# Routed experts in pairs for one chunk of tokens, 512-column products, router on raw logits, output weights scaled in a step of their own

**Trace summary.** How to read it: one execution, slowest core, us unless ns; L and a number is a source line. 1 busy time by engine, 2 the same in 40 slices (tenths; PEclk the granted TensorE clock), 3 DMA queues, 4 the chain that set the end, 5 groups by cost and what they waited for, 6 DMA issues and landing times.

```text
span 136.5 us, 3350 instructions; the slowest of 8 cores (133.7 to 136.5 us)
## 1 busy us (share of the span) xinstructions
PE 125.0 (92%) x1144; PEld 91.9 (67%) x1144; DVE 106.7 (78%) x357; ACT 87.2 (64%) x200; POOL 44.3 (32%) x72
## 2 busy tenths in 40 slices
PE   6998998879999999999999699798898999999992
PEld 2343554546469999989974247344455799999991
DVE  3457988985669999899899990789754899879951
ACT  4012299949956885387843859851789777636940
POOL 3143292794130050126103242344532475220000
PEclk9999999999999999999999959999999999999999
DMA  3669800000000000000000000000000000001001
GB/s 103 154 178 255 290 28 7 0 0 5 0 0 5 2 0 0 7 0 0 0 0 5 0 2 5 0 0 0 0 5 5 5 0 0 0 0 43 2 0 38
DMA packets 1968, 3.91 MB, mean 29 GB/s; under 512 B 160, under 2 KB 1184, under 8 KB 1952
## 3 DMA queue, kind: packets, MB, share of 16 engines
q1 hardware_dynamic: 1664, 3.09, 7.8%
q10 hardware_dynamic: 288, 0.61, 2.1%
HBM read 3.44 MB, written 0.26 MB: 27 GB/s over the span
## 4 chain that ended last, share of the span: by engine, by line
PE 70%; DVE 19%; ACT 5%; issue 4%; DVEq 0%
PE psum L677 12%; PE psum L511 9%; PE psum L605 8%; PE psum L657 7%; PE psum L659 6%; PE psum L658 6%; PE psum L667 6%; DVE qs L991 5%; PE psum L542 3%; PE psum L536 3%; ACT probs L751 2%; PE psum L592 2%; PE psum L616 2%; PE psum L572 2%; PE psum L635 2%
## 5 line engine op out<-in xcount | busy, mean ns | idle before, releaser
L751 ACT ACTIVATE probs<-psum 128x1024 f32<-128x1024 f32 x32 | 30.9, 1034 | 5.4 <-PE psum L592 5.3
L511 PE MATMUL psum<-warm 128*128 128x512 bf16 x80 | 24.7, 429 | 3.9 <-DVE qs L991 1.8
L772 ACT ACTIVATE probs<-psum,half_gates 128x128 f32<-128x128 f32 x72 | 21.6, 371 | 9.6 <-DVE half_squares L1142 4.8
L657 PE MATMUL psum<-w_hi,x_hi 128*128 128x256 f32 x72 | 22.3, 310 | 0.0
L1170 DVE SCALAR_TENSOR_TENSOR probs<-probs,half_squares,psum 128x128 f32<-128x128 f32 x72 | 20.8, 342 | 0.3
L991 DVE TENSOR_REDUCE qs<-psum 128x4 fp32r<-128x1024 f32 x16 | 19.0, 1220 | 1.7 <-PE psum L572 1.6
L659 PE MATMUL psum<-w_hi,x_lo 128*128 128x256 f32 x72 | 20.1, 280 | 0.0
L658 PE MATMUL psum<-w_lo,x_hi 128*128 128x256 f32 x72 | 20.1, 279 | 0.0
L677 PE MATMUL psum<-w,probs 128*128 128x128 f32 x144 | 19.9, 276 | 0.0
L814 POOL TENSOR_TENSOR rstd<-vare,minus_half 128x2 f32<-128x2 f32 x8 | 5.7, 708 | 41.2 <-DVE vare L923 41.2
L677 PEld LDWEIGHTS psum<-w,probs 128*128 128x128 f32 x144 | 17.9, 191 | 0.0
(11 more groups left out here) (119 smaller groups left out, 206.8 us busy)
## 6 DMA issues: line engine op xcount, KB each, us to landing
w<-in_w SPq DMA_DIRECT2D x3, 576.0 KB, 7.1
late<-in_late SPq DMA_DIRECT2D x1, 776.0 KB, 9.5
small<-in_small ACTq DMA_DIRECT2D x1, 344.0 KB, 5.0
front<-in_front ACTq DMA_DIRECT2D x1, 256.0 KB, 3.9
x<-in_x SPq DMA_DIRECT2D x2, 128.0 KB, 4.7
out<-x SPq DMA_DIRECT2D x2, 128.0 KB, 2.0
```

Of the source, the lines that this page charges most:

```text
L511: pe.matmul(banks(step)[:, 0:512], warm[:, 0:P], warm[:], start=True, stop=True)
L657: pe.matmul(to_c, x_hi_c, hi, start=True, stop=False)
L751: act.activation(probs[s][:, 2 * (g % 4):2 * (g % 4) + 2, :, :].rearrange("p j c s -> p (j c s)"), banks(("scores", layer, s, g // 2), g % ...
L772: ins = act.activation(to[:, c, :], of[:, c, :], ACT.Tanh, scale=half_gates[s][:, c, e:e + 1])
```

**Timings so far.**

| what | value |
|---|---|
| time, median of 3 runs | 138.27 us (138.19 to 138.29) |
| the profiled execution's own time | 138.32 us |
| its span, slowest of 8 cores | 136.5 us (133.7 to 136.5 over the cores) |
| PE busy | 125.0 us, 92% of the span |
| DVE busy | 106.7 us, 78% |
| ACT busy | 87.2 us, 64% |
| POOL busy | 44.3 us, 32% |
| products of `up` (L657, L658, L659), 128x256 | 22.3, 20.1 and 20.1 us, 72 each |
| products on the zero tile (L511) | 24.7 us, 80 |
| `lg_keep` (L1069), 8 instructions | 1.4 us |

**Computes.**

```python
def _L0_ffn_ref(x, gate_w, w1, w2, w3, w1s, w2s, w3s):
    xt = x.reshape(bs * slen, dim)
    logits = xt @ gate_w.T
    scores = jax.nn.softmax(logits.astype(jnp.float32), axis=1).astype(x.dtype)
    top_scores, sel = jax.lax.top_k(scores, TOP_K)
    ...
    routed_in = xt[token_idx] * top_scores_sorted[:, None]
    out_routed = jnp.zeros_like(routed_in)
    for e in range(NUM_EXPERTS):
        m = (eid == e)[:, None]
        xe = jnp.where(m, routed_in, 0.0)
        h = jax.nn.silu(xe @ w1[e]) * (xe @ w3[e])
        out_routed = out_routed + jnp.where(m, h @ w2[e], 0.0)
    hs = jax.nn.silu(xt @ w1s[0]) * (xt @ w3s[0])
    out = hs @ w2s[0]
    out = out.at[token_idx].add(out_routed)
    return out.reshape(bs, slen, dim)
...
x = x + _L0_attn_a_ref(_layernorm(x, axis=-1), ...)
x = x + _L0_ffn_ref(_layernorm(x, axis=-1), ...)
x = x + _L0_attn_b_ref(_layernorm(x, axis=-1), ...)   # ends in attn @ Wo.T
x = x + _L0_ffn_ref(_layernorm(x, axis=-1), ...)
```

**Change tried.**

- `cells(u)` maps a unit to two (chunk, expert) pairs: unit 0 is the shared expert on both chunks; units 1 to 8 are two neighbouring routed experts on one chunk. The units' number, their PSUM (one bank of 512 columns) and all later steps of a unit keep their sizes.
- `up` of units 1 to 8 makes three 512-column products where it made six of 256 columns.
- `lg_keep`, which copied the logits from PSUM scaled by rstd, is dropped: the maxima, the shift and the indices read the raw logits in PSUM, and the exponential takes rstd as its scale, as two instructions in place of one.
- The scaling of B's output weights leaves the second `w_high` step for a step `wo_scale`.
- PLAN and ROOM have new numbers for nearly every step; IDLE holds 46 products where it held 68. `wo_scale` stands at 32.11, `w_high` at 21.41 and 25.60 (19.04 and 22.74 before).

```diff
+def cells(u):
+
+    if u == 0:
+        return [(0, 0), (1, 0)]
+    return [((u - 1) % CHUNKS, 1 + 2 * ((u - 1) // CHUNKS) + n) for n in range(2)]
 
 
...
@@ -650,10 +657,15 @@
                     to = claim(("up", layer, s, e))
                     pe.wait_ge(w_lo_ready, 2)
                     pe.wait_ge(*xlo_sb.upto(layer, s))
-                    hi, lo = (w[:, e, :, :].rearrange("p i d -> p (i d)") for w in (w13_hi, w13_lo))
-                    for c in range(CHUNKS):
+                    if e == 0:
+                        chunks, width = range(CHUNKS), 1
+                    else:
+                        chunks, width = (cells(e)[0][0],), 2
+                    first = cells(e)[0][1]
+                    hi, lo = (w[:, first:first + width, :, :].rearrange("p e i d -> p (e i d)") for w in (w13_hi, w13_lo))
+                    for n, c in enumerate(chunks):
                         x_hi_c, x_lo_c = (of[s][:, c * P:(c + 1) * P] for of in (x_hi, x_lo))
-                        to_c = to[:, c * 2 * P:(c + 1) * 2 * P]
+                        to_c = to[:, n * 2 * P:(n + width) * 2 * P]
                         pe.matmul(to_c, x_hi_c, hi, start=True, stop=False)
                         pe.matmul(to_c, x_hi_c, lo, start=False, stop=False)
                         ins = pe.matmul(to_c, x_lo_c, hi, start=False, stop=True)
...
                     pe.wait_ge(*ht_sb.upto(layer, s, e + 1))
-                    for c in range(CHUNKS):
-                        ins = pe.matmul(to[:, c * P:(c + 1) * P], hid_t[s][:, e % RING, c * P:(c + 1) * P], w2[:, e, :],
-                                        start=(e == 0 and c == 0), stop=(e == NE - 1 and c == CHUNKS - 1),
-                                        skip_group_check=True)
+                    for n, (c, expert) in enumerate(cells(e)):
+                        ins = pe.matmul(to[:, c * P:(c + 1) * P], hid_t[s][:, e % RING, n * P:(n + 1) * P], w2[:, expert, :],
+                                        start=(e == 0 and n == 0), stop=(e == NE - 1 and n == 1), skip_group_check=True)
                     ins.then_inc(y_mm.of(s), 1)
 
...
 
                 def gate_exp(layer, s, i):
                     act.wait_ge(*shift_sb.upto(layer, s))
-                    act.activation(power[s][:], shifted[s][:], ACT.Exp).then_inc(pow_sb.of(s), 1)
+                    act.wait_ge(*rstd_sb.upto(layer, s, 1))
+                    for c in range(CHUNKS):
+                        ins = act.activation(power[s][:, c, :], shifted[s][:, c, :], ACT.Exp, scale=rstd[s][:, c:c + 1])
+                    ins.then_inc(pow_sb.of(s), 1)
 
                 def tanh(layer, s, e):
 
@@ -768,8 +782,8 @@
 
                         act.wait_ge(*u_sb.upto(layer, s, e - RING + 1))
                     act.wait_ge(*(gates_sb if e else rstd_sb).upto(layer, s))
-                    for c in range(CHUNKS):
-                        ins = act.activation(to[:, c, :], of[:, c, :], ACT.Tanh, scale=half_gates[s][:, c, e:e + 1])
+                    for n, (c, expert) in enumerate(cells(e)):
+                        ins = act.activation(to[:, n, :], of[:, n, :], ACT.Tanh, scale=half_gates[s][:, c, expert:expert + 1])
                     ins.then_inc(th_sb.of(s), 1)
 
                 def hid_keep(layer, s, e):
...
-                def lg_keep(layer, s, i):
+                def logits_of(layer, s):
+                    return banks(("logits", layer, s, 0))[:, 0:CHUNKS * E].rearrange("p (c e) -> p c e", e=E)
+
+                def tops(layer, s, i):
+
                     dve.wait_ge(*lg_mm.upto(layer, s))
-                    of = banks(("logits", layer, s, 0))[:, 0:CHUNKS * E].rearrange("p (c e) -> p c e", e=E)
-                    dve.wait_ge(*rstd_sb.upto(layer, s, 1))
-                    for c in range(CHUNKS):
-                        ins = dve.tensor_scalar(lg[s][:, c, :], of[:, c, :], rstd[s][:, c:c + 1], None, ALU.mult)
-                    ins.then_inc(lg_sb.of(s), 1)
-
-                def tops(layer, s, i):
-
-                    dve.wait_ge(*lg_sb.upto(layer, s, 1))
-                    for c in range(CHUNKS):
-                        ins = dve.max(top[s][:, c, :], lg[s][:, c, :])
-                    ins.then_inc(lg_sb.of(s), 1)
+                    for c in range(CHUNKS):
+                        ins = dve.max(top[s][:, c, :], logits_of(layer, s)[:, c, :])
+                    ins.then_inc(top_sb.of(s), 1)
 
                 def shifted_of(layer, s, i):
 
-                    dve.wait_ge(*lg_sb.upto(layer, s, 2))
-                    dve.tensor_tensor(shifted[s][:], lg[s][:], top[s][:, :, 0:1].broadcast_to([P, CHUNKS, E]),
+                    dve.wait_ge(*top_sb.upto(layer, s))
+                    dve.tensor_tensor(shifted[s][:], logits_of(layer, s), top[s][:, :, 0:1].broadcast_to([P, CHUNKS, E]),
                                       ALU.subtract).then_inc(shift_sb.of(s), 1)
 
                 def index_of(layer, s, i):
 
-                    dve.wait_ge(*lg_sb.upto(layer, s, 2))
-                    for c in range(CHUNKS):
-                        ins = dve.max_index(index[s][:, c, :], top[s][:, c, :], lg[s][:, c, :])
+                    dve.wait_ge(*top_sb.upto(layer, s))
+                    for c in range(CHUNKS):
+                        ins = dve.max_index(index[s][:, c, :], top[s][:, c, :], logits_of(layer, s)[:, c, :])
                     ins.then_inc(idx_sb.of(s), 1)
 
                 def picks(layer, s, i):
...
@@ -1202,10 +1211,12 @@
 
                     dve.wait_ge(loaded[("w1", "w3")[n]], 16)
                     dve.tensor_copy(w13_hi[:, :, n, :], (w1, w3)[n]).then_inc(w_hi_ready, 1)
-                    if n == 1:
-                        dve.wait_ge(loaded["late"], 16)
-                        dve.tensor_scalar(wout["B"], wout["B"], 4 * (1.0 - LAMBDA_INIT), None, ALU.mult
-                                          ).then_inc(wo_ready, 1)
+
+                def wo_scale(layer, s, i):
+
+                    dve.wait_ge(loaded["late"], 16)
+                    dve.tensor_scalar(wout["B"], wout["B"], 4 * (1.0 - LAMBDA_INIT), None, ALU.mult
+                                      ).then_inc(wo_ready, 1)
 
                 def lam(layer, s, i):
                     dve.wait_ge(lam_ready, 1)
```

```diff
 IDLE = {
-    ("x_turn", "A", 0, 0): 11, ("project", "A", 0, 0): 1, ("x_turn", "A", 1, 0): 1, ("project", "A", 1, 0): 9,
-    ("k_turn", "A", 0, 0): 2, ("q_turn", "A", 0, 0): 3, ("scores", "A", 0, 0): 5, ("q_turn", "A", 0, 1): 4,
-    ("q_turn", "A", 1, 0): 1, ("values", "A", 1, 1): 1, ("maxima", "B", 0, 1): 2, ("x_turn", "B", 1, 0): 2,
-    ("project", "B", 1, 0): 3, ("maxima", "B", 0, 3): 2, ("scores", "B", 0, 1): 1, ("k_turn", "B", 1, 0): 1,
-    ("q_turn", "B", 1, 0): 2, ("maxima", "B", 1, 0): 1, ("values", "B", 0, 2): 1, ("o_turn", "B", 0, 1): 1,
-    ("m_turn", "B", 1, 0): 5, ("scores", "B", 1, 0): 3, ("a_turn", "B", 0, 0): 3, ("m_turn", "B", 1, 1): 1,
-    ("o_turn", "B", 1, 0): 2,
+    ("x_turn", "A", 0, 0): 3, ("project", "A", 0, 0): 2, ("x_turn", "A", 1, 0): 4, ("project", "A", 1, 0): 3,
+    ("project", "A", 1, 1): 2, ("k_turn", "A", 0, 0): 1, ("k_turn", "A", 0, 1): 3, ("q_turn", "A", 0, 1): 2,
+    ("scores", "A", 0, 1): 4, ("values", "A", 0, 1): 1, ("values", "A", 1, 1): 2, ("k_turn", "B", 0, 1): 3,
+    ("x_turn", "B", 1, 0): 2, ("scores", "B", 0, 0): 1, ("maxima", "B", 0, 3): 2, ("q_turn", "B", 1, 1): 2,
+    ("k_turn", "B", 1, 1): 1, ("o_turn", "B", 0, 1): 1, ("m_turn", "B", 1, 0): 1, ("scores", "B", 1, 0): 4,
+    ("a_turn", "B", 0, 0): 2,
 }
+
+
```

More of the change, by code:

```diff
@@ L66 @@
[L66 to L95, removed]
@@ L96 @@
-        "at_keep": ((28.84,), (38.54,)),
-        "out_project": ((29.84,), (39.05,)),
-        "residual": ((30.49,), (39.82,)),
+        "stats": ((4.80,), (6.70,)),
+        "aggregate": ((5.33,), (8.11,)),
+        "guard": ((5.66,), (9.36,)),
+        "rstd": ((6.12,), (9.82,)),
+        "norm": ((5.73,), (9.43,)),
+        "x_turn": ((6.30,), (10.00,)),
+        "xt_keep": ((6.72,), (10.59,)),
+        "project": ((7.21, 7.85), (11.07, 12.15)),
+        "qkv_keep": ((8.30, 8.83), (12.47, 13.00)),
@@ new lines @@
+        "fill_q": ((0.60,), (17.60,)),
+        "identity_copy": ((5.53,), ()),
+        "fill_k": ((6.77,), (14.71,)),
+        "scales": ((7.12,), ()),
+        "shifts": ((9.82,), (18.72,)),
+        "lam_exp": ((44.34,), ()),
+        "lam": ((48.27,), ()),
+        "square": ((9.48, 9.80), (13.64, 13.97)),
+        "sums": ((9.96, 10.28), (14.09, 14.41)),
+        "root": ((10.40, 10.85), (14.77, 14.96)),
+        "over": ((10.94, 11.20), (16.89, 18.46)),
+        "rms": ((11.46, 11.79), (17.27, 19.21)),
@@ new lines @@
+        "q_scale": ((10.59,), (14.72,)),
+        "fill_v": ((7.66,), (16.26,)),
+        "split": ((12.13, 13.53), (18.87, 20.23)),
+        "lo": ((12.64, 14.04), (19.55, 20.74)),
+        "v_keep": ((17.83,), (22.64,)),
+        "bias": ((18.19,), (15.60,)),
+        "w_high": ((21.41,), (25.60,)),
+        "wo_scale": ((32.11,), ()),
```

(154 more changed lines are left out.)

75 lines of the change are left out of this document (8 added, 67 removed), and 100 rows, old and new, of the table ROOM.

**Predicted.** TensorE was taken to bound the two expert stages. From 138.3 us, gains of 1.2, 0.7 and 0.1 gave 136.3; 0.3 given back made 136.6 us, range 134.9 to 138.6.

**Outcome.** The kernel now needs 1.6% less time.

The kernel after took 137.34 us (median of 20, 135.38 to 139.20), the kernel before 138.22 us (median of 20). The ratio is 0.984 with a 95% interval of 0.982 to 0.986, which is 136.0 us; it compares undisturbed executions alone and so leaves out those of after in which a core lost TensorE clock for longest (and one of before, of 151.2 us). The executions with such a core are half: in 11 of the 22 executions on record at least one core had a mean granted clock of 0.96, and they took 137.4 to 139.2 us, the other 11 took 135.4 to 137.3.

What follows compares the result with a forecast made beforehand.

Steps and rivals of the forecast that it cites:

- Wide products: In the expert stages, 512-column fp32r products take a pair of experts from 0.70 to 0.65 us; 1.2 us gained over 32 units.
- Scaling moved: In A, scaling B's output weights leaves the chain it held for 1.76 us; 0.7 us counted, TensorE and ScalarE limiting next.
- Idle-time products: TensorE gets 22 fewer of them in the new order and may lose clock for longer; no gain counted.
- Router: Dropping the logits' copy, 1.4 us of VectorE, shortens each sequence's router chain; the exponential gains an instruction; 0.1 us counted.
- the new order: Nearly every step of the kernel is reordered; 0.3 us given back for it.
- The way to a slower time: Two further low-clock stretches like B's cost 3.2 us, giving 139.5 us; slower by over 0.2% had chance 0.14.

**Why the prediction came out right in time and wrong in its largest step.**

The forecast was 136.6 us. Without the long clock losses the kernel takes 136.0 us, and the median of 20 executions is 137.34; both lie in the forecast range of 134.9 to 138.6.

The main cause of the gain is in layer A, in two places. The scaling of B's output weights, an instruction of 0.22 us, took 1.84 us behind a GpSimd instruction and held the queries' copy; and eight products on a zero tile held the first transpose of the kernel. With those two edits alone (the scaling in a step of its own, and 3 instead of 11 such products) the kernel before took 134.71 us in place of 138.19, and its cores at full clock ended at 132.2 us in place of 134.3; the whole change brings them to 132.5.

- *Wide products, counted at 1.2 us: the step that failed.* The forecast had a pair of experts take 0.65 instead of 0.70 us of TensorE, with the pace of a 512-column product from a bf16 row, 0.22 us. In fp32r one takes 0.23 us and one of 256 columns half of that, 0.116 (0.35 us for three), so a pair of experts costs 0.70 us either way. With the wide products alone the kernel took 138.06 us against 138.19, and between the end of A and the end of the kernel the cores at full clock gained 0.2 us (97.3 against 97.5). The Trainium skill, TensorE: Matmul & The Clock Gate, section Back-to-back issue gap, gives 262 cycles for 256 columns and 518 for 512, by which joining two products would save 6 cycles, and the three joins of a pair of experts 18, an estimate of 0.01 us. The trace agrees in that almost nothing is saved; its own distances are longer than the 0.109 and 0.216 us that these cycles come to at 2.4 GHz, 0.116 and 0.23 us.
- *Scaling moved, counted at 0.7 us: right, the size too small.* The forecast let TensorE and ScalarE, as the next limits, take back over half of the wait. Alone the move brought 136.76 us against 138.19, a ratio of 0.990 (0.988 to 0.991). On every core the stretch of A from the second weight copy to the end of A for the first sequence shrank from 9.3 to 8.3 us: of the 1.6 us that the instruction no longer takes, 1.0 arrived.
- *Idle-time products: the step that was missing from the gains.* The forecast saw 22 fewer of them only as a danger to the clock. Eight of these stood between the ready tokens and the first transpose, which began on average 3.2 us after the statistics before and 1.8 us after them with 3 products. Alone, 3 in place of 11 brought 136.04 us, and 1.2 us at full clock. This gain, which the forecast did not have, and the 1.2 us of the wide products, which it had and which did not come, cancel. That is luck, and it is why the time came out close.
- *Router, counted at 0.1 us: not told apart.* It was not run alone. Together with the new order, the wide products and the other idle-time products it gave nothing at full clock (132.5 us against 132.2 without them). So the 0.3 us that the forecast gave back for the new order is not told apart either.
- *The way to a slower time, clock lost for longer: it came true in half of the executions.* The forecast priced a stretch at the clock that it had not, 1.6 us, and two more of them at 3.2 us. A stretch was 3.4 us at half clock and made a core 1.25 us later before (98.75 us from the end of A to the end against 97.50). VectorE was busy for 3.86 of 4 us there, so TensorE was not alone in setting the pace. In the profiled execution of after one core ran at half clock for 10.2 us in B; it needed 101.55 us for that part against 97.9, 3.65 us more, and executions with a core of that mean clock (0.96) took 137.4 to 139.2 us. The cause is four idle-time products fewer ahead of one turn in B, where VectorE's maxima hold TensorE up: in after, putting them back left no core below a mean clock of 0.974 and brought the median from 137.34 to 136.48 us, though cores at full clock got 0.7 us slower; in the old order with the two edits of A, taking them away brought it from 134.71 to 137.34. Not every core is hit: two of eight waited as long in the same place and kept the full clock, and why was not found.

The two edits of A gave the kernel 3.5 us (138.19 to 134.71), but 2.1 us at full clock. The traces show where the difference comes from in the main. Before, a core that lost clock for 3.4 us ended 2.1 us after the others (136.4 against 134.3), and only 1.25 us of that is the loss. In the profiled execution the two cores that lost clock had also left A last, at 35.1 us, the others at 33.5 to 34.7: their first transpose had come at 9.1 us, behind products on the zero tile that ran 0.43 us apart for longer, and on the others at 7.5 to 8.8 us. In 13 of the 14 executions of before some core lost clock, and each of these had a span of 136.2 to 136.5 us. With the two edits all cores leave A within 0.9 us (31.4 to 32.3), the loss costs 1.28 us, and two of the four executions had no core with a loss (134.25 and 134.28 us, the other two 135.13 and 135.44). Why the loss fell on late cores before stays open; in the profiled execution with the scaling alone moved it fell on two that were not among the latest.

**What to carry to other kernels.**

Take the pace of a product from a row of the same type: here 96 fewer instructions with the same columns left TensorE's busy time at 124.9 us against 125.0. Look for a short VectorE instruction that takes many times its length (1.84 us in place of 0.22 here), and see what GpSimd was doing at its end. Products that only keep the clock up have two prices, that of standing in front of ready work (1.2 us here) and that of being absent (2.6 us here), so set each by what the step behind it waits for, and judge them over many executions and all cores, since a single profile shows one draw. To price an edit, measure the same stretch on every core: a median over cores at full clock mixes in which cores were late or lost clock.

**What the runs showed of the hardware.**

- A core's span falls on steps that go with its mean clock. In after they were 132.5, 133.5, 134.75 and 135.95 us for 1.00, 0.987, 0.975 and 0.96. Which cores were hit changed from one execution to the next with the same program.
- After TensorE had idled for 1.36 us in B, the clock of six of eight cores fell to half for 6.8 us, on one of them while TensorE was busy for 3.93 of 4 us; two cores with the same 1.37 us kept the full clock. One core of after lost 10.2 us at a stretch.
- A loss costs less than the clock that is missing: 3.4 us at half clock made a core 1.25 us later before, 10.2 us made one of after 3.65 us later.
- At the start the same 23 products on the zero tile took 7.9 us on one core and 6.3 us on another of the same execution (9.10 and 7.49 less 1.18), 0.43 us apart at first and 0.22 us later, while the profile's granted clock is 1.00 throughout.
- A 512-column product in fp32r starts 0.23 us after the one before it and one of 256 columns 0.116 us, against 0.22 us for 512 columns in bf16, all at full clock.
- A product on the zero tile delays a turn whose input is ready. With four put back in after, the turn came 0.9 us later counted from the end of A, and cores at full clock lost 0.7 us.
